# A six-layer local-attention stack: engine programs reordered, roots moved from GpSimd to VectorE, cosine product read from PSUM

### What is the reference?

```python
for i in range(DEPTH):                    # 6 layers, 16 heads of 64, window 32
    x = attn_layer(shift_tokens(x), Wqkv[i], q_scale[i], k_scale[i], Wo[i]) + x
    x = ffn_layer(shift_tokens(x), ...) + x
# attn_layer
q, k, v = jnp.split(x @ Wqkv, 3, -1)      # each 1024 wide, 16 heads
q = l2norm(q) * qs; k = l2norm(k) * ksc
q = q * cos * scale + rotate_half(q) * sin * scale
k = k * cos * inv + rotate_half(k) * sin * inv
sim = jnp.einsum('bhwie,bhwje->bhwij', bq, bk2) * QK_SCALE   # own and last window
attn = jax.nn.softmax(where(mask, -max, sim), -1)
out = jnp.einsum('bhwij,bhwje->bhwie', attn, bv2) @ Wo
# ffn_layer
hg = layernorm(x) @ W1 + b1; a, gate = jnp.split(hg, 2, -1)
return a * gelu(gate) @ W2 + b2
```

### What does the change do?

The cosine product on VectorE reads the projection's PSUM bank and no longer its copy `raw`; the copy stays, for the squares and for the rotated half on GpSimd. The bank is then held until the cosine product is done. The inverse root is computed on VectorE from a seed by integer arithmetic and two further steps, eight chained instructions on 128x32, for q and k together; both scalings are on GpSimd. The subtraction of the maximum is gone: ScalarE subtracts it as a bias in 16 exponentials of 64 columns that read PSUM. The fetch of a tile, the first of a batch too, stands in the step before. The order of the four engines' programs is new.

```diff
+ROOT = 8
+MAGIC, NEAR_A, NEAR_B, SIZE = 1595998201.0, 2.414, 6.243999408, 36.06488151
...
                 if kind_ == "p":
-                    unit, sig, count = there, (raw_ready, v_copied)[j_ // QKC], j_ % QKC + 1
+                    unit, sig, count = there, (u_ready, v_copied)[j_ // QKC], j_ % QKC + 1
...
# gpsimd
-            def root(a, m):
-                need(pool, asked[m], a, 1)
-                pool.tensor_tensor(inv[m][:], inv[m][:], c.half[:, 0:H], ALU.pow).then_inc(given[m].sem, 1)
...
+            def scale(a, m):
+                need(pool, added[m], a, 1)
+                need(pool, rooted, a, ROOT)
+                part = qk[a.s % 2][:, 2 * m:2 * m + 2, :].rearrange("p a (h d) -> p (a h) d", d=DH)
+                pool.tensor_tensor(part, part, inv[:, m, :].unsqueeze(2).broadcast_to([P, H, DH]), ALU.mult).then_inc(scaled[m].sem, 1)
...
# tensor, step: P0 P1 turn_weights P2 turn_q mix P3 turn_k feed_first(0,1) P4 turn_att scores feed_first(3) attend_out P5 feed_last
#       before: P0 turn_weights P1 mix feed_first P2 turn_q P3 turn_att turn_k P4 scores P5 attend_out feed_last
# scalar
-                need(act, u_ready, a, j + 1 - QKC)
                 act.activation(raw[:, j, :], bank_of(now, "p", j)[:], ACT.Copy).then_inc(raw_ready.sem, 1)
...
-            def exponentials(b1):
-                for g in range(2):
-                    need(act, sub_ready, b1, g + 1)
-                    half = pr[:, 4 * g:4 * g + 4]
-                    act.activation(half, half, ACT.Exp).then_inc(exp_ready.sem, 1)
+            def exponentials(b1, h):
+                need(act, maxd, b1, h + 1)
+                if h == 0:
+                    need(act, PT_done, b1, 0)
+                    need(act, totd, b1, 0)
+                for p in range(HP):
+                    ins_ = act.activation(pr[:, p, h, :], pS[:, h, p, :], ACT.Exp, bias=mx[:, h * HP + p:h * HP + p + 1])
+                ins_.then_inc(exp_ready.sem, 1)
...
+                if a and (now.s < TB - 1 or more):
+                    fetch(Tile_(a.n, a.s + 1) if now.s < TB - 1 else Tile_(a.n + 1, 0), later)
+                if b1:
+                    exponentials(b1, 0)
                 if a:
                     value(now, 1)
-                    if now.s < TB - 1:
-                        fetch(Tile_(a.n, a.s + 1), now.later)
                 if b1:
-                    exponentials(b1)
+                    exponentials(b1, 1)
...
# vector
-                                  raw[:, j, :].rearrange("p (h d) -> p h d", d=DH), table, ALU.mult).then_inc(u_ready.sem, 1)
+                                  bank_of(now, "p", j)[:].rearrange("p (h d) -> p h d", d=DH), table, ALU.mult).then_inc(u_ready.sem, 1)
...
+            def roots(a):
...
+                ch.link(dve.tensor_scalar(size[:], ssq[:].rearrange("p a h -> p (a h)"), 1e-24, SIZE, ALU.max, ALU.mult))
+                ch.wait()
+                ch.link(dve.tensor_scalar(seed[:].bitcast(I32), size[:].bitcast(I32), -0.5, MAGIC, ALU.mult, ALU.add))
+                ch.wait()
+                ch.link(dve.tensor_tensor(turn_a[:], seed[:], seed[:], ALU.mult))
...
-            def soften(b1):
...
+            def maxima(b1):
                 need(dve, s_done, b1, 1)
...
+                need(dve, exp_ready, b1, 0)
+                for h in range(2):
+                    dve.reduce_max(mx[:, h * HP:(h + 1) * HP], pS[:, h], AX.X, negate=True).then_inc(maxd.sem, 1)
...
# vector, step: total invert center cos0 cos1 cos2 normalize cos3 squares0 add0 squares1 maxima roots settle residual add1 moments hidden
#       before: center total cos0 invert cos1 normalize cos2 squares0 moments ask0 cos3 add0 squares1 settle ask1 soften residual add1 hidden scale_k
```

More of the change, by code:

```diff
@@ L1322 @@
 MADE = 18
+ROOT = 8
+MAGIC, NEAR_A, NEAR_B, SIZE = 1595998201.0, 2.414, 6.243999408, 36.06488151
+I32 = mybir.dt.int32
 def local_stack(c, stream):
@@ L1349, in local_stack @@
         qk = [sb(f"qk{n}", [P, QKC, CW]) for n in range(2)]
-        ssq = [sb(f"ssq{n}", [P, H]) for n in range(2)]
-        inv = [sb(f"inv{n}", [P, H]) for n in range(2)]
+        ssq = sb("ssq", [P, 2, H])
+        size, seed, near = (sb(n, [P, 2 * H]) for n in ("size", "seed", "near"))
+        turn_a, turn_b = sb("turn_a", [P, 2 * H]), sb("turn_b", [P, 2 * H])
+        inv = sb("inv", [P, 2, H])
         qT = sb("qT", [P, HP, P])
@@ L1378, in local_stack @@
         v_copied, v_in = G("v_rows_copied", 2), G("v_windows_in", 16 * 16)
-        summed, asked, given = ([G(f"{n}{m}") for m in range(2)] for n in ("ssq_summed", "qk_root_asked", "qk_root_given"))
+        summed = [G(f"ssq_summed{m}") for m in range(2)]
+        rooted = G("qk_rooted", ROOT)
         added, scaled = ([G(f"{n}{m}") for m in range(2)] for n in ("rot_added", "qk_scaled"))
@@ L1382, in local_stack @@
         ktail, s_done = G("ktail"), G("ls_done")
-        maxd, sub_ready, exp_ready, totd, inv_ready = G("ls_max", 2), G("ls_sub", 2), G("ls_exp", 2), G("ls_sum"), G("ls_inv")
+        maxd, exp_ready, totd, inv_ready = G("ls_max", 2), G("ls_exp", 2), G("ls_sum"), G("ls_inv")
         PT_done, PT_ready, pv_done, att_ready = G("PT_done", 2), G("PT_ready", 2), G("lpv_done"), G("att_ready", 2)
@@ L1399, in local_stack, with __init__ @@
         class Now:
-            def __init__(self, n, s, later=False):
+            def __init__(self, n, s):
                 a = Tile_(n, s)
-                self.later = later
                 self.a, self.b1, self.b2 = (x if x.exists() else None for x in (a, a.back(1), a.back(2)))
@@ L1416, in walk, with walk_batches, batch @@
                 step(Now(NB, s))
[L1418 to L1421, removed]
+        def walk_batches(eng, step):
+            def batch(n, more, later):
                 for s in range(TB):
[L1423 to L1426, removed]
+                    step(Now(n, s), more, later)
+            batch(0, True, False)
+            with eng.Fori(1, B - 1) as n:
+                batch(n, True, False)
+            batch(B - 1, True, True)
+            with eng.Fori(B, NB - 1) as n:
+                batch(n, True, True)
+            batch(NB - 1, False, True)
             for s in range(6):
-                step(Now(NB, s))
+                step(Now(NB, s), False, True)
         FULL = [(s, k, j) for s in range(TB) for k, j in [("p", j) for j in range(6)] +
@@ L1586, in step @@
                 if a:
[L1587 to L1597, removed]
+                    for j in range(QKC):
+                        rotate(a, j)
                 if now.b1:
@@ L1603, in step @@
                                        ones, ALU.subtract if last else ALU.mult).then_inc(ktail.sem, 1)
+                if a:
+                    scale(a, 0)
+                if now.g and now.stage == 0:
+                    need(pool, root_asked, now.g, 1)
+                    pool.tensor_tensor(work[:, 6, :], work[:, 6, :], c.half[:, 0:CH], ALU.pow).then_inc(root_given.sem, 1)
+                if a:
+                    scale(a, 1)
             walk(pool, step)
@@ L1621, in turn_weights @@
                 for p in range(HP):
+                    if p == 0:
+                        need(pe, exp_ready, b2, 2)
                     if p % 4 == 0:
-                        need(pe, exp_ready, b2, p // 4 + 1)
-                        need(pe, k_copied, b2, p // 4 + 1)
+                        need(pe, aoT_ready, b2, p // 4 + 1 - 2)
                     ins_ = pe.transpose(pT[p // 4][:, p % 4, :], pr[:, p, :, :].rearrange("p a d -> p (a d)"), c.ident[:])
@@ L1631, in mix @@
                 need(pe, v_in, b2, 16 * 16)
-                need(pe, sub_ready, b2, 2)
                 pe.matmul(pS[:, 0, 0, 0:2], c.identb[:], c.identb[:, 0:2], start=True, stop=True)
@@ L1650, in turn_qk @@
                             need(pe, q_copied, b1, p // 4 + 1)
-                            need(pe, aoT_ready, b1, p // 4 + 1 - 2)
                     ins_ = pe.transpose(pT[p // 4][:, p % 4, :], src[:, p, :], c.ident[:])
@@ L1660, in turn_att @@
                         need(pe, att_ready, b2, p // 4 + 1)
-                        need(pe, q_copied, b2, p // 4 + 1 + (2 if now.b1 else 0))
+                        need(pe, k_copied, b2, p // 4 + 1 + (2 if now.b1 else 0))
                     ins_ = pe.transpose(pT[p // 4][:, p % 4, :], att[:, p * P:(p + 1) * P], c.ident[:])
@@ L1683, in attend_out @@
             def attend_out(b2):
-                need(pe, aoT_ready, b2, 2)
                 need(pe, wo_in, Layer(b2.layer), 16)
@@ L1687, in attend_out @@
                 for p in range(HP):
+                    if p % 4 == 0:
+                        need(pe, aoT_ready, b2, p // 4 + 1)
                     ins_ = pe.matmul(pO[:, 0:P], wo[:, p, :], aoT[:, p, :], start=p == 0, stop=p == HP - 1)
@@ L1726, in step @@
                     project_(now, 0)
+                    project_(now, 1)
                 if b2:
                     turn_weights(b2)
[L1729 to L1734, removed]
                 if a:
```

(107 more changed lines are left out.)

### What did one profiled run look like?

The page is one execution under the profiler, slowest core; times in us unless marked ns, Lnnn a source line. Parts: engine busy times, 40 slices in busy tenths (PEclk is TensorE's granted clock), DMA queues, the critical chain, the costliest instruction groups (busy, mean ns, idle before and its releaser), DMA issues. The chain is left out here.

```text
span 7681.8 us, 211439 instructions
## 1 busy us (share of the span) xinstructions
PE 6328.1 (82%) x80192; PEld 3638.2 (47%) x80192; DVE 5395.8 (70%) x9338; ACT 3783.6 (49%) x6270; POOL 3354.8 (44%) x2503
## 2 busy tenths in 40 slices
PE   6888688888888888888888888877999958888888
PEld 3333355555555555555555555543444423334555
DVE  6565788778788887788877888877555556564444
ACT  3444455555555555555555555545343434444222
POOL 1000677777777777777776777751000010000000
PEclk8888899999999999999999999998999978888999
DMA  2100222222222222222212221214222221001000
GB/s 66 30 25 25 52 52 49 59 54 51 47 59 54 50 52 59 53 49 49 66 47 51 56 57 47 52 35 150 66 66 66 50 52 31 26 25 37 1 0 12
DMA packets 326485, 370.13 MB, mean 48 GB/s; under 512 B 80208, under 2 KB 219600, under 8 KB 325584
## 3 DMA queue, kind: packets, MB, share of 16 engines
q1 hardware_dynamic: 325584, 357.87, 18.7%
HBM read 115.64 MB, written 39.85 MB: 20 GB/s over the span
## 5 line engine op out<-in xcount | busy, mean ns | idle before, releaser
L1570 POOL TENSOR_TENSOR rot_local<-raw_local,tab_local 128x256 f32<-128x256 f32 x1536 | 1346.7, 901 | 689.8 <-ACT raw_local L1775 683.0
L1617 PE MATMUL pA_local<-wqkv_local,xsT_local 128*128 128x512 f32 x2304 | 1290.5, 644 | 140.1 <-ACT xsT_local L1767 101.1
L1576 POOL TENSOR_TENSOR inv_local<-inv_local,minus_half 128x16 f32<-128x16 f32 x384 | 1180.6, 3074 | 347.9 <-DVE inv_local L1917 330.7
L1775 ACT ACTIVATE raw_local<-pA_local 128x512 f32<-128x512 f32 x768 | 458.4, 597 | 868.0 <-PE pA_local L1617 855.3
L1896 DVE TENSOR_TENSOR qk_local<-raw_local,tab_local 128x512 f32<-128x512 f32 x768 | 621.0, 809 | 305.4 <-ACT raw_local L1775 303.2
L832 DVE TENSOR_REDUCE peaks_low_rank<-ring_low_rank 128x1 f32<-128x512 f32 (+3 forms) x608 | 399.7, 663 | 331.5 <-PE ring_low_rank L717 216.7
L1923 DVE TENSOR_TENSOR qk_local<-qk_local,rot_local 128x1024 f32<-128x1024 f32 x384 | 590.1, 1537 | 7.6 <-POOL rot_local L1570 1.7
L1652 PE MATMUL pT_local<-ident,qk_local 128*128 128x128 f32 x3072 | 449.1, 288 | 177.1 <-ACT aoT_local L1796 152.6
L1911 DVE TENSOR_REDUCE ssq_local<-sq_local 128x16 f32<-128x1024 f32 x384 | 465.5, 1212 | 166.2 <-ACT sq_local L1780 165.7
L832 DVE TENSOR_REDUCE peaks_rope<-ring_rope 128x1 f32<-128x512 f32 (+3 forms) x608 | 376.4, 658 | 258.1 <-PE ring_rope L717 213.0
L832 DVE TENSOR_REDUCE peaks_mha<-ring_mha 128x1 f32<-128x512 f32 (+3 forms) x608 | 376.4, 658 | 255.1 <-PE ring_mha L717 212.3
(11 more groups left out here) (402 smaller groups left out, 13384.1 us busy)
## 6 DMA issues: line engine op xcount, KB each, us to landing
v_local<-vt_local SPq DMA_DIRECT2D x3072, 64.0 KB
scratch_low<-split_low_rank SPq DMA_DIRECT2D x64, 384.0 KB, 2.6
k_low_rank<-scratch_low SPq DMA_DIRECT2D x128, 128.0 KB
q_low_rank<-scratch_low SPq DMA_DIRECT2D x32, 384.0 KB
k_mha<-scratch_mha SPq DMA_DIRECT2D x96, 96.0 KB
wqkv_local<-in_local_wqkv SPq DMA_DIRECT2D x36, 256.0 KB, 3.7
k_rope<-scratch_mha SPq DMA_DIRECT2D x96, 96.0 KB
q_low_rank<-scratch_low SPq DMA_DIRECT2D x32, 256.0 KB
```

Of the source, the lines that this page charges most:

```text
L1570: ins_ = pool.tensor_tensor(ro[:, :, m * half:(m + 1) * half], rw[:, :, (1 - m) * half:(2 - m) * half], sine, ALU.mult)
L1576: pool.tensor_tensor(inv[m][:], inv[m][:], c.half[:, 0:H], ALU.pow).then_inc(given[m].sem, 1)
L1617: pe.matmul(bank_of(now, "p", j)[:], xsT[a.s % 4][:, 0:P], wqkv[:, j * CW:(j + 1) * CW], start=True, stop=True) \
L1775: act.activation(raw[:, j, :], bank_of(now, "p", j)[:], ACT.Copy).then_inc(raw_ready.sem, 1)
```

### How long did it take before?

| | |
|---|---|
| time, median of 3 | 7712.7 us (7710.32 to 7725.2) |
| profiled execution: time, span | 7683.61 us, 7681.8 us |
| busy over the span | PE 6328.1 (82%), DVE 5395.8 (70%), ACT 3783.6 (49%), POOL 3354.8 (44%) |
| 2000 to 3000 us, inside the stack | PE 822.29, DVE 802.77, ACT 566.93, POOL 747.77; granted clock 0.95 |
| 1400 to 4600 us | 1716 matmuls of the projections, 12 to a tile: 143 tiles, 22.4 us each |
| the exponential of half a tile, 128x512 (same stretch) | 624 ns, two to a tile |
| the root of 128x16 on GpSimd (same stretch) | 3073 ns, two to a tile |

### Did it help?

Change in run time: -0.61%.

| | before | after |
|---|---|---|
| median of 4 | 7718.95 us (7710.32 to 7730.85) | 7671.81 us (7666.33 to 7676.18) |
| ratio, 95% interval | | 0.9939 (0.9923 to 0.9955) |
| profiled execution's own time | 7683.61 us | 7671.89 us |

Timed once more on another occasion, the same two kernels gave 7721.3 and 7664.82 us, ratio 0.9928 (0.9910 to 0.9946). The change makes the kernel 0.6 to 0.7% faster, about 47 us where 110 us were forecast.

The account below looks back on a forecast made before the run. It took neither TensorE (82% busy) nor VectorE (80%) as a pure bound, dependencies making up the rest. 50 us from shorter steps plus 60 us from the early fetch, about 110 us, gave 7600 us, range 7330 to 7800 us.

Parts of the forecast that it names:

- the early fetch: At a batch's start, fetching its first tile one step early removes most of TensorE's 67 us wait: 60 us in 24 batches.
- the walk through the steps: Local stack, durations added along the path: some 83 us in four tiles against about 84 before, 50 us less over 192 tiles.
- The walk's price for the feed-forward steps: Local stack: feed-forward steps estimated at 20 to 23 us each, beside a loop of about 17 us.
- The new path: scores, maximum, exponentials, total, cosine, free bank: Local stack: this chain must end before the third projection gets a free bank; the loop was put at about 17 us.
- Relief of VectorE by about 2 us a tile: Local stack: work removed from VectorE less the root operations added, a net loss of about 2 us of 18.
- Sixteen small exponentials at 0.25 us, 4 us a tile: ScalarE in the local stack: 16 exponentials of 64 columns, 0.25 us each, 4 us against 1.25 us before.
- Eight chained root operations, 2 us: VectorE in the local stack: eight short chained operations added, 1.5 us at 0.19 us each, some 2 us with waits.
- The slower side (7860 us): Local stack: exponentials and root chain dearer, bank held longer, each tile gains 0.8 us, giving 7860 us; chance of slower 0.28.

### Why the prediction came out on the right side and was too large

The kernel was forecast at 7600 us, 110 us faster, and is about 47 us faster (ratio 0.9939, 0.9923 to 0.9955). The main cause of the outcome is two effects against each other. The reordered programs, with the roots on VectorE, both scalings on GpSimd and the maximum subtracted inside the exponentials, gain 2.2%: with only the cosine product put back to read the copy, the kernel took 7512.4 us beside 7682.8 us of before, ratio 0.9781 (0.9764 to 0.9797). How that gain is shared among these parts was not measured. Reading the cosine product from PSUM gives 1.6% back by the ratios, some 120 us, because the PSUM bank stays taken until VectorE comes to it. The traces agree: from the first tile's first copy to the last tile's, the local stack took 4228.6 us before, 4206.8 us in the changed kernel and 4063.0 us with the read from the copy, so there the read from PSUM costs 143.8 us.

The forecast added 60 us for the early fetch to 50 us for the walk through the steps. Both terms failed, the first by more.

- **The early fetch of a batch's first tile, 60 us: a step that failed.** The forecast took TensorE's wait for the fetch, 67.1 us in 17 turns, and let a third of it go back to the loop's turn, the jump back after eight tiles. The wait did go. But TensorE's wait for issue at the same place, 31.1 us before, became 58.4 us, and with the fetch alone put late again the two together were only 10.2 us more (68.6 us in 17 turns). That kernel's local stack took 4206.0 us, no longer than the 4206.8 us with the early fetch. Timed, it took 7661.1 us, ratio 0.9972 against 0.9939 and 0.9928 with the early fetch, beside a kernel before that itself moved by 0.5% between these occasions. So the fetch is worth nothing in the traces and at most some 30 us by the ratios.
- **The walk's price for the feed-forward steps, 20 to 23 us: a step that failed.** It set 83 us for four tiles against 84 us before, 50 us of gain; the traces have 88.9 against 89.4 us, the loop's turn and the fetch included, and the local stack became 22 us shorter in them. Before the third projection of a stage-1 step (the one that normalizes the group) TensorE idled 5.50 us, since the sum of rotated halves, the moments, the sum of the weights and the centring stand one behind another on VectorE, ahead of the cosine products that free the banks. After that its granted clock was 0.50, and the pair of matmuls took 2.08 us and not 1.02. Neither this queue, nor the slowed sum, nor the clock was in the walk. The two stage-1 steps of eight tiles took 25.39 and 31.67 us (the second with the loop's turn) against 22.89 and 29.43 us before, 4.7 us more, which took back most of the 6.0 us that five others gained. A net gain of 1.0 us in eight tiles was left, where the walk had 2 us and the fetch 2.5 us more.
- **The new path: scores, maximum, exponentials, total, cosine, free bank.** Its end was named rightly and its beginning was not. TensorE waited 225.3 us in 3200 us for the cosine product, and a move of two cosine products ahead of the sum and the centring, without a change of any engine's work, gave 7531.7 us, ratio 0.9803. But in one such step with a 5.50 us wait the exponentials had ended 3.3 us before the sum of the weights began: what held the bank was VectorE's own queue. In the same 3200 us VectorE waited only 39 us in all for exponentials before that sum.
- **Relief of VectorE by about 2 us a tile.** Held. Over 2000 to 3000 us its busy time fell from 802.77 to 727.10 us. With 22.4 and 22.2 us to a tile that is 18.0 and 16.2 us, 1.8 us less. One cost was not in the sum: the second sum of rotated halves now runs beside GpSimd's scaling of q, and the two sums of a tile rose from 1.54 to 1.79 us each in the mean. With that sum moved ahead of the roots the mean was 1.35 us and the kernel took 7562.6 us, ratio 0.9850.
- **Sixteen small exponentials at 0.25 us, 4 us a tile.** A little less: eight of them ran in 1.75 us, 3.5 us a tile; a record is 333 ns long, but they overlap.
- **Eight chained root operations, 2 us.** Held. They ran from 2750.58 to 2752.33 us, 1.75 us.
- **The slower side (7860 us)** named exponentials and roots dearer than estimated, with the bank held longer, at 0.8 us a tile. The first two did not cost more. The bank alone did cost about that much, 0.6 us a tile by the ratios and 0.75 us by the local stack in the traces; the rest of the change had gained more than forecast.

The forecast of 110 us in all priced the rest of the change too low (168 us by the ratio 0.9781) and put no price of its own on the bank (some 120 us). These two errors partly cancelled, so that the side came out right is in part luck.

### What carries over to other kernels?

A read that moves from a copy to PSUM saves the reading engine time, but it makes the bank's life as long as that engine's queue. Before such a move, list what stands ahead of the reader in its program in the worst step, not the mean one, and put the readers of scarce banks first. When work moves between engines, look for two instructions that now run at the same time on VectorE and GpSimd: here one swap with a neighbour gained 0.9%, more than the 0.6 to 0.7% of the whole change. A wait at a loop's turn is not gained by removing its last releaser if the waiting engine has an issue wait of its own just below it: here 65.8 us of waits for a fetch gave way to 58.4 us of issue.

### What did the runs show of the hardware?

- **VectorE and GpSimd held each other up by what they read.** The cosine product took 691 ns from PSUM with rotations at 729 ns beside it, and 987 ns from SBUF with rotations at 987 ns. The sum of 128x1024 took 1.21 us in the mean where it stood ahead of the roots, with no scaling beside it. In the changed kernel it took 2.52 us when GpSimd's scaling had started 0.46 us before it, and 1.50 us as the first sum of the same tile, which began 0.41 us before a GpSimd operation ended:

```profile
2745.41 0.72 POOL L1596 TENSOR_TENSOR kT_local<-kT_local,one 128x256 f32<-128x256 f32 x1
2745.72 1.50 DVE L1947 TENSOR_TENSOR qk_local<-qk_local,rot_local 128x1024 f32<-128x1024 f32 x1
```

  The Trainium skill, SBUF — State Buffer, section "SBUF: two separate sides", states that the two share a port pair as an exclusive lock for a whole instruction, which a VectorE operation with two SBUF inputs needs against a GpSimd one that reads SBUF. The trace agrees: the sum reads two SBUF tensors and ended 1.08 us after the scaling's end (2755.39 and 2754.31) and 1.09 us after the other operation's end (2747.22 and 2746.13); the cosine product from PSUM has only its table in SBUF.
- **TensorE's clock fell after a stall of 5.50 us.** The granted clock was 0.98 in the idle stretch, 0.50 in the four microseconds after it and 0.67 in the next. After the shorter waits left by the two moved cosine products, 2.9 us in the mean in tile 7's step, the pair of matmuls was still slow in 20 of 22 steps. Over 2000 to 3000 us the granted clock was 0.95 before, 0.93 after, and 0.96 with the bank freed at the copy. The Trainium skill, TensorE: Matmul & The Clock Gate, section "What's actually happening", states that the gate passes 1.2 or 2.4 GHz by how busy the array has lately been; the rows agree.
- **The loop's turn cost TensorE about 3 us of issue.** 58.4 us in 18 times, at most 3.6 us, with nothing else to wait for that the profile shows.
